# A graph layer and a sparse mixture of experts: the last loads and stores on two queues, in six parts

## What was changed

The loads of the parts with an odd number go from SyncE's queue to ScalarE's; all stores go to ScalarE's queue, behind its loads. ScalarE waits for the scatters as SyncE does. The last quarter, in two parts of two row tiles before, is cut into parts of 2, 1 and 1. SyncE still waits for all stores at the end.

```diff
-    cuts = [0, NT // 4, NT // 2, 3 * NT // 4, 7 * NT // 8, NT]
+    cuts = [0, NT // 4, NT // 2, 3 * NT // 4, NT - 2, NT - 1, NT]
     PART = [slice(lo, hi) for lo, hi in zip(cuts, cuts[1:])]
...
             for q, part in enumerate(PART):
-                sp.dma_start(z_buf[:, part].rearrange("p i k d -> p i (k d)"), z_dram[:, part]).then_inc(z_loaded[q], 16)
-            out_v = out.rearrange("(i p) d -> p i d", p=P)
-            for q, part in enumerate(PART):
-                sp.wait_ge(out_ready, q + 1)
-                sp.dma_start(out_v[:, part], x_mid[:, part]).then_inc(out_sent, 16)
+                if q % 2 == 0:
+                    sp.dma_start(z_buf[:, part].rearrange("p i k d -> p i (k d)"), z_dram[:, part]).then_inc(z_loaded[q], 16)
             sp.wait_ge(out_sent, 16 * len(PART))
...
+            for u in range(RING):
+                act.wait_ge(y_sent[u], 16 * len(range(u, NTILE, RING)))
+            z_dram = y_tokens.rearrange("(i p k) d -> p i (k d)", p=P, k=TOPK)
+            for q, part in enumerate(PART):
+                if q % 2:
+                    act.dma_start(z_buf[:, part].rearrange("p i k d -> p i (k d)"), z_dram[:, part]).then_inc(z_loaded[q], 16)
+            out_v = out.rearrange("(i p) d -> p i d", p=P)
+            for q, part in enumerate(PART):
+                act.wait_ge(out_ready, q + 1)
+                act.dma_start(out_v[:, part], x_mid[:, part]).then_inc(out_sent, 16)
```

## What the kernel has to compute

```python
x = x + gnn(layernorm(x), adj, W, b)         # D^-1/2 (adj + I) D^-1/2 (x W^T + b)
h = layernorm(x)
dispatch = renormalized top-2 of softmax(h @ gate_w + gate_b)       # 16 experts
hidden = silu(h @ w1[e]) * (h @ w2[e])                              # width 256
x = x + sum over e of dispatch[e] * (hidden @ w3[e])
```

## The kernel as it stood

| | us |
|---|---|
| time, median of 3 runs | 228.4 (227.16 to 230.99) |
| profiled execution, its own time | 229.83 |
| span of its trace | 228.1 |
| TensorE busy | 191.4 |
| VectorE busy | 146.2 |
| GpSimd busy | 115.6 |
| ScalarE busy | 100.8 |

### One profiled run, no edit

How to read it: one execution, slowest core, us unless ns; L and a number is a source line. 1 busy time by engine, 2 the same in 40 slices (tenths; PEclk the granted TensorE clock), 3 DMA queues, 4 the chain that set the end, 5 groups by cost and what they waited for, 6 DMA issues and landing times.

```text
span 228.1 us, 4282 instructions
## 1 busy us (share of the span) xinstructions
PE 191.4 (84%) x1349; PEld 166.3 (73%) x1349; DVE 146.2 (64%) x503; ACT 100.8 (44%) x235; POOL 115.6 (51%) x149
## 2 busy tenths in 40 slices
PE   6699989999899999989796437999999999999100
PEld 6499867777589999979785335888888888887000
DVE  2677964949917785787977832566666666665045
ACT  2199786886310173241011202666666666665000
POOL 4451122221131477767687791266666666666400
PEclk9999999999999999999998575899999999999955
DMA  6998888798929954731011103123323223210098
GB/s 233 368 399 295 300 305 325 267 402 270 160 26 303 317 167 152 239 118 38 12 48 38 47 23 95 47 72 91 82 85 101 77 71 87 70 47 0 2 303 249
DMA packets 29178, 36.11 MB, mean 158 GB/s; under 512 B 3400, under 2 KB 26066, under 8 KB 27108
## 3 DMA queue, kind: packets, MB, share of 16 engines
q1 hardware_dynamic: 26336, 31.53, 43.9%
q0 software_dynamic: 2528, 4.24, 5.6%
q10 hardware_dynamic: 292, 0.07, 0.2%
HBM read 29.42 MB, written 7.39 MB: 161 GB/s over the span
## 4 chain that ended last, share of the span: by engine, by line
PE 61%; DMA 14%; DVE 13%; POOL 5%; issue 3%; SPq 1%; ACT 0%; POOLq 0%; DVEq 0%
PE two_banks L614 12%; PE bank L772 9%; DVE row_sum L922 6%; DMA a_rows<-in_adj 5%; PE two_banks L793 5%; PE two_banks L795 5%; PE two_banks L794 5%; PE two_banks L575 5%; PE bank L761 5%; POOL x_sorted L490 3%; PE bank L614 3%; DMA adjT<-y_tokens 3%; DMA x_mid<-in_x 3%; PE two_banks L779 2%; PE bank L583 2%
## 5 line engine op out<-in xcount | busy, mean ns | idle before, releaser
L522 POOL DMA_INDIRECT y_tokens<-a_rows x47 | 45.6, 971 | 31.2 <-issue 22.2
L490 POOL DMA_INDIRECT x_sorted<-a_rows,slot x32 | 34.8, 1088 | 14.4 <-issue 7.6
L614 PE MATMUL two_banks<-scaled,adjT 128*128 128x128 f32 x320 | 40.3, 279 | 0.0
L614 PEld LDWEIGHTS two_banks<-scaled,adjT 128*128 128x128 f32 x320 | 37.4, 192 | 0.0
L1146 DVE TENSOR_TENSOR a_rows<-a_rows,two_banks 128x256 f32<-128x256 f32 x47 | 19.8, 421 | 26.6 <-ACT a_rows L884 26.6
L822 ACT COPY adjT<-two_banks 128x1024 f32<-128x1024 f32 x32 | 31.0, 1019 | 9.5 <-PE two_banks L575 9.5
L575 PEld LDWEIGHTS two_banks<-ident,a_rows 128*128 128x128 f32 x256 | 29.9, 146 | 7.0 <-issue 4.1
L575 PE MATMUL two_banks<-ident,a_rows 128*128 128x128 f32 x256 | 32.5, 283 | 2.1 <-ACT adjT L822 1.9
L772 PE MATMUL bank<-w_raw,a_rows 128*128 x188 | 28.8, 276 | 0.1
L884 ACT ACTIVATE a_rows<-two_banks 128x256 f32<-128x256 f32 x47 | 18.0, 383 | 22.6 <-PE two_banks L795 22.6
L922 DVE TENSOR_REDUCE row_sum<-a_rows 128x1 f32<-128x2048 f32 x12 | 27.4, 2280 | 0.0
(11 more groups left out here) (131 smaller groups left out, 294.2 us busy)
## 6 DMA issues: line engine op xcount, KB each, us to landing
a_rows<-in_adj SPq DMA_DIRECT2D x16, 1024.0 KB, 7.1
a_rows<-x_sorted SPq DMA_DIRECT2D x47, 65.0 KB, 1.8
w_raw<-in_L_ffn_w SPq DMA_DIRECT2D x6, 384.0 KB, 6.6
w_raw<-in_L_ffn_w SPq DMA_DIRECT2D x2, 768.0 KB, 6.1
adjT<-y_tokens SPq DMA_DIRECT2D x3, 512.0 KB, 5.2
x_sorted<-pad SPq DMA_DIRECT2D x17, 65.0 KB, 5.8
x_mid<-in_x SPq DMA_DIRECT2D x4, 256.0 KB, 6.0
w_raw<-in_L_ffn_w SPq DMA_DIRECT2D x2, 512.0 KB, 4.7
```

Source lines behind the costliest of these rows:

```text
L490: nc.gpsimd.indirect_dma_start(x_sorted, bass.IndirectOffsetOnAxis(ap=slot[:, u, k, t:t + 1], axis=0), rows[:, u, t, k, :], None).then_inc ...
L522: nc.gpsimd.indirect_dma_start(y_tokens, bass.IndirectOffsetOnAxis(ap=xg[:, t % XRING, D + 1:ROW].bitcast(U32), axis=0), y_out[:, u, :], N ...
L614: mm = nc.tensor.matmul(acc_bank(g)[:, t * D:(t + 1) * D], blocks[:, first + t, j, :], scaled[:, j, :], start=j == 0, stop=j == NT - 1)
```

## Forecast, written ahead of the run

The end was bound by the first load's landing, VectorE's 6.0 us and the last store. Terms 1.4 + 0.1 - 0.2 gave about 1.3 us at worst, taken as 1.0: 229.4 us against 228.4, range 227.6 to 231.0.

## On the chip

Run time went up by 1.0%.

The changed kernel took 230.18 us (229.6 to 231.67, four runs) against 228.51 us for the kernel before (227.16 to 230.99, four runs): a ratio of 1.0102, 95% interval 1.006 to 1.0143. It is slower in these runs, by about 1%. Some executions fall into a slower state; the ratios and their intervals here leave these out and the times in us do not, so the two can differ a little. Single executions of either kernel differ by more than that, and the profiled execution of the changed kernel, 229.6 us with a span of 227.9, is no longer than that of before. So the two traces are compared from the point at which the end begins, the landing of the last scatter: 215.52 us before, 214.27 after.

The account below looks back on a forecast made before the run.

Parts of the forecast that it names:

- Issuing sooner gains little: After the last scatter: SyncE's five load issues in 2.55 us become two streams, but only the first precedes the first landing.
- The first two loads are served in turn: At the first loads: both land near 221.2 us instead of the first at 219.8, so VectorE starts about 1.4 us later.
- VectorE's 6.0 us: VectorE's additions for all 16 row tiles, from 219.81 to 225.83 us, hardly stopping after the first load lands; unchanged work.
- The sixth part: One more part at the end adds two short additions on VectorE, some 0.1 us.
- the short last store: At the drain: the smaller last part saves perhaps 0.2 us on the last store.
- The sum: Whole end: 1.4 + 0.1 - 0.2, about 1.3 us later at worst, taken as 1.0 us.
- ScalarE's issues cost what SyncE's do: Issue of loads and stores: ScalarE's cost the same as SyncE's and wait for the same things; no size added.
- The way to a shorter time: At the end: first queue's transfers go first, later parts come sooner, the short last part shortens the drain; 227.9 us.

## Afterwards

### Why the prediction was right

**The main cause.** The change made the kernel slower because the loads that VectorE needs first, the first and the third, now share the transfer rate with the second and fourth, which ScalarE issues at the same time: the first lets VectorE start 0.98 us later than before, the third 1.03 us. With the split of the loads alone, the end lasted 13.54 us from the landing of the last scatter instead of 12.58 and 12.66 in two traces of the kernel before; with everything but the split it lasted 12.62. The changed kernel itself needed 13.63 and 13.71.

**Issuing sooner gains little: right.** The prediction said that the DMA engines were already full. They moved 329 to 394 GB/s with one queue and 311 to 394 with two, and the last 128 KB load landed about 8.7 us after the last scatter (SyncE's third issue began near 215.4 us and took 7.6 to land, with the scatter at 214.27), where the last load of before landed about 8.6 us after it (217.7 plus 6.4, scatter at 215.52). The Trainium skill's page "DMA: Bandwidth & Descriptors", section "Issuing engines are not separate DMA queues", says that starting transfers from several engines saves only the time to issue them, because they run on the same 16 DMA engines and interleave; the traces agree, with a 1.1 us shorter issue and no earlier last landing.

**The first two loads are served in turn, and the first lands 1.4 us late: right in kind, too large.** When the first addition started, ScalarE's queue had moved 0.52 MB and SyncE's 0.62, where one queue had moved 0.81 before. The first addition came 0.98 us later (5.27 against 4.29 us after the last scatter), not 1.4: the second load landed near 220.0 us (issued at 214.42, 5.6 us to land), and the first addition had begun at 219.54, so the first load kept about a third of its lead.

**VectorE's 6.0 us follow the first landing with hardly a stop: nearly right as a sum, not as the path.** The prediction let the first landing set the end. The chain of waits names the third load, in the changed kernel and in the kernel before. Before, the additions of the first three parts start 1.51 and 1.50 us apart, though the two additions of a part take only 1.34 us when the next part is there (219.54 to 220.88 in the changed kernel): there the landings, not VectorE, set the pace. In the changed kernel VectorE gains on the second part and then waits 0.32 us for the third (0.40 in a second trace). From the first addition to the third pass 3.06 us (3.15 in the second trace) instead of 3.01 (3.00), so the third load adds only 0.05 to 0.15 us to the delay of the first. That ScalarE's fourth load holds it back fits the bytes: 2.22 MB had gone through by the third addition, where 1.87 had before. By the chain an early first load alone would not have brought the time back; no run tried that.

**The sixth part costs 0.1 us and the short last store saves 0.2: the first too small, the second right.** From the third addition to the end of the last pass 3.27 us instead of 3.01, so the extra part costs 0.26. From there to the end of the span pass 2.03 us instead of 2.27, so the shorter last store gives 0.24 back. With both kept and the loads in one queue the figures are 3.26 and 2.04, and the end came after 12.62 us, as in the kernel before (12.58 and 12.66).

**The sum.** Measured in the traces it is 0.98 + 0.05 + 0.26 - 0.24, or 1.05 us; the prediction added 1.4 + 0.1 - 0.2, or 1.3, and took 1.0 "if the first load keeps most of its lead". The first load did keep some of its lead, but the 0.3 us taken off for it was not worked out, and the sixth part was under-sized by 0.16. That 1.0 and 1.05 are so close is in part luck. The stated range, 227.6 to 231.0 us, would have held the kernel before as well, so it is the traces and not the total that bear out the mechanism.

**ScalarE's issues cost what SyncE's do: right.** With all loads issued by ScalarE and all stores by SyncE, the first addition started 4.38 us after the last scatter and the end came after 12.67 us, as in the kernel before (228.76 us against 229.15, 95% interval of the ratio 0.9952 to 1.0036).

**The way to a shorter time did not come about.** It needed the first queue to be served first; nothing in the traces shows that.

**The size of the whole.** The first four runs put the change at 1.7 us (230.18 against 228.51), more than the 1.05 us that the end explains. Run again, twelve executions of the changed kernel against eighteen of the kernel before, it was 0.8 us between the medians and a ratio of 1.0046 (1.0011 to 1.0082). In the traces the last scatter landed at 214.27 and 214.19 us in the changed kernel and at 215.52 and 213.24 in the kernel before, so there is no sign of a cost ahead of the end; a small one is not ruled out.

### What to carry to other kernels

Where the DMA engines are already full, as here, a second queue did not move more; it changed the order in which data arrived. If work starts on the first part as soon as it lands, keep the loads in one queue in the order of need, and follow each later wait too: here the third landing set the end, not the first, even before the change. Where single executions scatter by more than the change is worth, measure in the trace from the event at which the changed stretch begins.

### What the runs showed of the hardware

Two queues with work were served about evenly, but not at every moment. From the start of the transfers to just before the first addition (216.38 to 219.48 us in the changed kernel) the bytes went nearly by halves (packets, MB, share of the 16 engines):

```profile
q1 hardware_dynamic: 568, 0.57, 54.4%
q10 hardware_dynamic: 523, 0.52, 48.7%
```

The Trainium skill's page "DMA: Bandwidth & Descriptors", section "Queues, rings and completion order", says that each DMA engine goes round its queues packet by packet; the even shares agree with that. Within the stretch there is an exception. At 218.67 us SyncE's queue had moved 0.51 MB, nearly the 0.52 MB of its first load; in the next 0.4 us it moved 0.01 MB and ScalarE's 0.13. In the second trace of the changed kernel the same 0.4 us show 0.02 and 0.12. With one queue there is no such pause: in the kernel before, from 218.72 to 219.52 us, where the first load's bytes end and the second's begin, the queue moved 0.15 and 0.16 MB in 0.4 us each. What makes the pause is open.

What the author had not expected is the size of the effect of a small second transfer: in one execution, 128 KB on ScalarE's queue put off the first addition by 0.6 us (0.5 against a second trace of the kernel before), where its bytes at 375 GB/s are 0.35 us.
